# k, v and conv1 of a transformer block in passes of 256 moving columns instead of 512

**Trace summary.** How to read it: one execution, slowest core, us unless ns; L and a number is a source line. 1 busy time by engine, 2 the same in 40 slices (tenths; PEclk the granted TensorE clock), 3 DMA queues, 4 the chain that set the end, 5 groups by cost and what they waited for, 6 DMA issues and landing times.

```text
span 187.0 us, 3489 instructions
## 1 busy us (share of the span) xinstructions
PE 182.0 (97%) x1346; PEld 171.4 (92%) x1346; DVE 140.6 (75%) x278; ACT 113.9 (61%) x224; POOL 32.4 (17%) x36
## 2 busy tenths in 40 slices
PE   7899999999999999999999999999999999999994
PEld 7899998999999898989988999888998999999993
DVE  0759565969698555983981996999884995898994
ACT  4297449967472895672387378999796633622220
POOL 3370050140611200000002000201130200020571
DMA  5976769737200000000000000000000001101106
GB/s 214 375 309 208 245 238 394 268 114 241 101 0 4 0 0 0 4 0 0 0 4 0 0 0 4 4 0 0 4 0 0 4 0 56 56 4 50 62 5 224
DMA packets 5200, 14.91 MB, mean 80 GB/s; under 512 B 704, under 2 KB 960, under 8 KB 5184
## 3 DMA queue, kind: packets, MB, share of 16 engines
q1 hardware_dynamic: 5184, 14.69, 22.0%
HBM read 12.59 MB, written 2.10 MB: 79 GB/s over the span
## 4 chain that ended last, share of the span: by engine, by line
PE 89%; DVE 4%; DMA 2%; ACT 2%; POOL 1%; issue 1%; SPq 0%; DVEq 0%
PE ps L290 18%; PE ps L292 18%; PE ps L291 18%; PE ps L348 7%; PE ps L429 4%; PE ps L433 4%; PE ps L431 4%; PE ps L455 4%; PE ps L317 2%; PE ps L321 2%; PE ps L393 2%; PE ps L494 2%; DMA u<-lead 2%; PE ps L310 2%; POOL r L964 1%; PE ps L405 1%
## 5 line engine op out<-in xcount | busy, mean ns | idle before, releaser
L659 ACT ACTIVATE xhi_ring<-x_ring 128x512 fp32r<-128x512 f32 (+1 forms) x36 | 27.3, 771 | 7.8 <-DMA x_ring<-lead 2.9
L290 PE MATMUL ps<-wtok_hi,xhi_ring 128*128 128x256 f32 x96 | 26.9, 280 | 0.0
L291 PE MATMUL ps<-wtok_hi,xlo_ring 128*128 128x256 f32 x96 | 26.6, 277 | 0.0
L292 PE MATMUL ps<-wtok_lo,xhi_ring 128*128 128x256 f32 x96 | 26.6, 277 | 0.0
L659 ACT ACTIVATE xn_hi<-ps 128x512 fp32r<-128x512 f32 x24 | 13.1, 593 | 11.7 <-PE ps L348 11.7
L796 ACT ACTIVATE x_ring<-ps,vecs 128x512 f32<-128x512 f32 x16 | 11.0, 685 | 14.2 <-PE ps L292 14.0
L290 PEld LDWEIGHTS ps<-wtok_hi,xhi_ring 128*128 128x128 f32 x96 | 18.0, 188 | 0.0
L292 PEld LDWEIGHTS ps<-wtok_lo,xhi_ring 128*128 128x128 f32 x96 | 18.0, 188 | 0.0
L291 PEld LDWEIGHTS ps<-wtok_hi,xlo_ring 128*128 128x128 f32 x96 | 18.0, 188 | 0.0
L290 PE MATMUL ps<-c_hi,xhi_ring 128*128 128x256 f32 x64 | 17.9, 280 | 0.0
L291 PE MATMUL ps<-c_hi,xlo_ring 128*128 128x256 f32 x64 | 17.7, 277 | 0.0
(11 more groups left out here) (144 smaller groups left out, 539.0 us busy)
## 6 DMA issues: line engine op xcount, KB each, us to landing
x_ring<-x SPq DMA_DIRECT2D x12, 512.0 KB, 4.7
out<-h SPq DMA_DIRECT2D x7, 256.0 KB, 2.0
x_ring<-lead SPq DMA_DIRECT2D x3, 512.0 KB, 7.0
wtok<-conv_w SPq DMA_DIRECT2D x2, 512.0 KB, 4.7
wtok<-qkv_w SPq DMA_DIRECT2D x1, 768.0 KB, 6.5
x_ring<-lead SPq DMA_DIRECT2D x2, 256.0 KB, 3.7
k<-lead SPq DMA_DIRECT2D x1, 512.0 KB, 4.3
x_ring<-chan SPq DMA_DIRECT2D x1, 512.0 KB, 3.8
```

The costliest lines, as they stand in the source:

```text
L290: nc.tensor.matmul(bank_ap, w_hi, m_hi_, start=first, stop=False)
L291: nc.tensor.matmul(bank_ap, w_lo, m_hi_, start=False, stop=False)
L292: return nc.tensor.matmul(bank_ap, w_hi, m_lo_, start=False, stop=last)
L659: nc.scalar.activation(dst, src, ACT.Copy).then_inc(done, 1)
```

**Old kernel.**

| what | value |
|---|---|
| time, median of 3 runs (lowest to highest) | 189.33 us (189.17 to 189.36) |
| time of the profiled execution | 188.7 us |
| its span in the trace | 187.0 us |
| granted TensorE clock, mean | 1.0 of full speed |
| PE (TensorE matmul) busy | 182.0 us, 97%, 1346 instructions |
| PEld (TensorE weight load) busy | 171.4 us, 92%, 1346 instructions |
| DVE (VectorE) busy | 140.6 us, 75% |
| ACT (ScalarE) busy | 113.9 us, 61% |
| POOL (GpSimd) busy | 32.4 us, 17% |

**Reference program.**

```python
def rmsnorm(x, scale):
    norm = jnp.linalg.norm(x, axis=-1, keepdims=True)
    return x * (scale * (x.shape[-1] ** 0.5 + EPS) / norm)

h = einsum('bhid,oi,od->bho', x, weighted_sum, weight)      # token mixer
y = layernorm(h)
qkv = einsum('bnc,fc->bnf', rmsnorm(y, scale1), qkv_w)       # 256 -> 3 * 256
q, k, v = the three parts, in 16 heads of 16
q, k = exp(-0.5 * q * q), exp(-0.5 * k * k)
kv = einsum('bhnd,bhne->bhde', k, v)
z = 1.0 / (einsum('bhnd,bhd->bhn', q, k.sum(2)) + 1e-06)
out = einsum('bhnd,bhde,bhn->bhne', q, kv, z)
y = y + gamma * (out @ proj_w.T + proj_b)
hdd = gelu(rmsnorm(y, scale2) @ conv1_w.T + conv1_b)         # 256 -> 512
h = h + y + gamma * (hdd @ conv2_w.T + conv2_b)              # 512 -> 256
h = h + real(ifft(fft(layernorm(h)) @ w_freq)) + bias
```

**Change tried.** The six passes of 512 columns that filled a bank become twelve of 256: first six for columns 0 to 255 of the bank (k; or the first two token tiles in conv1), then six for columns 256 to 511 (v; or the last two token tiles). The stationary operands are the same, each now used for two passes that do not follow one another. The bank's semaphore still comes from the last pass alone. `split_mm` is the three matmuls of a split product, and `pair_cols(p)` is columns 256p to 256p + 255.

```diff
                 if j < TT:
                     rows = slice(j * P, (j + 1) * P)
-                    for c in range(CH):
-                        nc.tensor.matmul(ps[:, bank, :], xn_hi[:, b, c, rows], qkv_hi[:, c, C:3 * C],
-                                         start=(c == 0), stop=False)
-                        nc.tensor.matmul(ps[:, bank, :], xn_hi[:, b, c, rows], qkv_lo[:, c, C:3 * C],
-                                         start=False, stop=False)
-                        mm = nc.tensor.matmul(ps[:, bank, :], xn_lo[:, b, c, rows], qkv_hi[:, c, C:3 * C],
-                                              start=False, stop=(c == CH - 1))
+                    for part in range(2):
+                        wc = slice((part + 1) * C, (part + 2) * C)
+                        for c in range(CH):
+                            mm = split_mm(ps[:, bank, part * C:(part + 1) * C], xn_hi[:, b, c, rows], xn_lo[:, b, c, rows],
+                                          qkv_hi[:, c, wc], qkv_lo[:, c, wc], c == 0, c == CH - 1)
...
-                for c in range(CH):
-                    cols = slice(j * P, (j + 1) * P)
-                    mm = split_mm(ps[:, CONV1_BANKS[n % 2], :], c1_hi[:, c, cols], c1_lo[:, c, cols],
-                                  xn_hi[:, b, c, :], xn_lo[:, b, c, :], c == 0, c == CH - 1)
+                for p in range(PAIRS):
+                    for c in range(CH):
+                        cols = slice(j * P, (j + 1) * P)
+                        mm = split_mm(ps[:, CONV1_BANKS[n % 2], pair_cols(p)], c1_hi[:, c, cols], c1_lo[:, c, cols],
+                                      xn_hi[:, b, c, pair_cols(p)], xn_lo[:, b, c, pair_cols(p)], c == 0, c == CH - 1)
                 mm.then_inc(c1_done, 1)
```

**Outcome.** Slower: a run takes 0.52% more time than it did.

The changed kernel takes 190.45 us (median of 11 runs, 189.99 to 191.25) against 189.36 us (11 runs, 188.48 to 189.84). The ratio is 1.0052 with a 95% interval of 1.0032 to 1.0072, that is 0.6 to 1.4 us more: slower by half a per cent. (The ratio is taken over all runs; the two medians alone would give 1.0058.)

What follows compares the result with a forecast made beforehand. The prediction took TensorE to bound the kernel through distances between starts of passes. Its 192 replaced passes summed to between -0.3 and +0.2 us, no change it could name, so it expected 189.3 us, range 188.4 to 190.4 us.

Steps and rivals of the forecast that it cites:

- TensorE sets the time: Whole kernel: TensorE is busy for 97% of the span and holds 89% of the chain that ended last.
- the moved columns stay the same: k, v and conv1: 192 passes of 512 columns become 384 of 256, with 192 weight loads added.
- no consumer starts sooner: k, v and conv1: no semaphore comes earlier than the end of the bank; no size given.
- the pair of short passes set equal to the long one: k, v and conv1: two 256-column passes cost 1.6 ns less to 1.3 ns more than one of 512.
- two paces: Passes throughout the kernel: a quicker and a slower pace, about 4 ns apart per pass; which one follows was left open.
- The way to a slower end: Short passes, attention and conv2 fall to the slower pace: 1.7 us more, 191.0 us; chance of slower by over 0.2%: 0.28.

**Why the prediction was wrong.**

The forecast was no change, 189.3 us, at most 190.4; measured were 190.45 us, slower by 0.5%. It said that TensorE sets the time, that the moved columns stay the same and that no consumer starts sooner. All of that holds: TensorE is busy for 97% of the span before and after, and the two stretches that hold the change are 0.79 us longer without new idle time on TensorE.

**The step that failed is the pair of short passes set equal to the long one, within either of two paces.** The forecast compared short and long passes that stood next to each other in the kernel before (226.7 against 228.3 ns in attention and k and v, 234.3 against 233 ns in attention and conv1) and summed the 192 replaced passes to between -0.3 and +0.2 us. Measured, they cost 0.42 us: k and v went from 22.59 to 23.15 us, conv1 from 23.02 to 22.88 us. The comparison took for granted that the short passes would take the pace of the attention next to them. In k and v they all took the slower one, 117.8 ns apart or 235.6 ns a pair, where the long ones had stood 225 to 237 ns apart, 229.7 on average. A nearer row lay in the kernel before: q is made from the same tiles in passes of 256 columns. A bank of q, two of k and v, and what follows:

```profile
67.36 0.28 PE L290 MATMUL ps<-qkv_hi,xn_hi 128*128 128x256 f32 x1
...
68.77 0.40 PE L429 MATMUL ps<-qkv_hi,xn_hi 128*128 128x512 f32 x1
...
70.15 0.39 PE L429 MATMUL ps<-qkv_hi,xn_hi 128*128 128x512 f32 x1
...
71.53 0.72 PE L455 MATMUL ps<-v,k 128*128 128x129 f32 x5
```

The bank of q takes 1.41 us, each of the others 1.38 us. An estimate from these rows, 16 banks times 0.03 us, gives 0.5 us for k and v.

**The main cause of the longer time is the slower pace of 256-column passes, in two places.** In k and v it is the split passes themselves, +0.56 us. Behind conv1 it is passes that the change leaves alone: conv1 became cheaper, but the conv2 and filter blocks between its banks run 117.6 ns apart instead of about 114, and conv2 grew by 0.44 us and the filter by 0.20 us, 0.64 us together. The sum of the forecast held nothing for them. Against this stand gains of 0.28 us in q and 0.14 us in conv1; attention lost 0.10 us in one place and won 0.10 us in another. With k and v alone split, the stretch from their first pass to the first of conv1 grew from 58.07 to 58.46 us and the stretch behind kept its 66.46 us; with conv1 alone split, the stretch behind grew from 66.46 to 66.86 us. These are the two parts of the whole change.

The link from conv1 to conv2 is shown by a kernel in which only every second one of the last ten conv1 banks is split: twelve conv2 passes took 1.41 to 1.42 us behind each of the five split banks and 1.37 to 1.38 us behind each of the five whole ones, in turns, within one execution.

**The way to a slower end was named, but held to be the less likely one.** The forecast had it that the short passes fall to the slower pace and take attention and conv2 with them: 0.6 us in k and v and 1.1 us in passes elsewhere, for 191.0 us. That is what happened, with k and v at the full 0.56 us but 0.64 us elsewhere, and with the gains in q and conv1 that this sum did not have. In the kernel before, three of the four attention blocks and the last conv2 and filter passes were at the slower pace already, and the attention behind conv1 went the other way.

**That an added pass costs a fixed amount is not the reason.** Splitting only the ten conv1 banks that alternate with conv2 adds 60 passes and 0.53 us, splitting five of them 30 passes and 0.45 us, splitting all sixteen 96 passes and 0.40 us, and splitting only the first six 36 passes and -0.09 us.

**What the traces say of the reason.** The weight loads' share of the span rose from 92% to 97%, so hardly any time is left in which TensorE moves columns and loads nothing. The trace of the changed kernel, weight loads, first at the quicker pace, then at the slower:

```profile
137.24 0.19 PEld L292 LDWEIGHTS ps<-xn_lo,c_hi 128*128 128x128 f32 x1
...
137.93 0.19 PEld L292 LDWEIGHTS ps<-c_lo,xhi_ring 128*128 128x128 f32 x1
```

The passes that these loads serve, and the pass ahead of each:

```profile
137.24 0.28 PE L291 MATMUL ps<-xn_hi,c_lo 128*128 128x256 f32 x1
137.35 0.28 PE L292 MATMUL ps<-xn_lo,c_hi 128*128 128x256 f32 x1
...
137.93 0.28 PE L291 MATMUL ps<-c_hi,xlo_ring 128*128 128x256 f32 x1
138.04 0.28 PE L292 MATMUL ps<-c_lo,xhi_ring 128*128 128x256 f32 x1
```

Load and earlier pass start together, and the next pass 0.11 us behind. With conv1 in passes of 128 and 384 columns, the narrow ones stood 112 ns apart, and so did their loads, while the 384-column ones stood 173 ns apart; passes of 512 stand about 230 ns apart. From the last two, 128 more columns cost 57 ns, and an estimate for 256 columns is 116 ns. So at 256 columns two limits lie within some 4 ns of each other, the 112 ns from load to load and the 116 ns of the columns, where at 512 they lie 118 ns apart. That this is why the short passes have two paces is an inference and was not tested.

The Trainium skill, page "TensorE: Matmul & The Clock Gate", section "Back-to-back issue gap", says that in a stream of loads and matmuls the spacing is set by both. This case's trace agrees for passes of 128 columns, whose 112 ns hardly differ from the 113.3 ns of 256. The section's formula for a single gap, N / 2.4 + 2.5 ns, would make each added pass cost 2.5 ns, an estimate of 0.5 us for 192 of them. The trace has 113.3 or 117.8 ns where the formula has 109.2, and about 230 ns where it has 215.8, and the cost does not go by the count of passes; here the measurement decides.

What stays open is what picks the pace at the start of a block. It is not the operands, since the same conv2 block has either; not the width of the last passes alone, since behind six passes of 384 columns six of ten conv2 blocks were quick and four slow; and not the count of passes. Nor does a block simply keep the pace of the one before. In the changed kernel most passes within the conv1 banks stand 113 to 114 ns apart, and the conv2 blocks behind them 118; and behind the last filter block, at the slower pace, conv2 is back at the quicker one:

```profile
171.13 0.28 PE L290 MATMUL ps<-m_hi,xn_hi 128*128 128x256 f32 x1
...
172.54 0.28 PE L290 MATMUL ps<-c_hi,xhi_ring 128*128 128x256 f32 x1
...
172.88 0.28 PE L290 MATMUL ps<-c_hi,xhi_ring 128*128 128x256 f32 x1
```

The twelve filter passes take 1.41 us (117.6 ns each), and three conv2 passes 0.34 us (113 ns each).

**What to carry to other kernels.**

Where TensorE sets the time, sum distances between starts over whole stretches of a trace, and take the price of a new pass from passes with the same operands and width. At 256 columns of fp32r the weight loads are under way as much of the time as the passes, so a split to half the width should bring something for it (a consumer that starts sooner), which this one, with its semaphore on the last pass, does not. A change of pass width can also alter the pace of unchanged passes behind it, so the blocks behind the edit have to be measured too. When the effect is below the scatter of single times, lengths of stretches between two landmarks of the trace, which repeated here within 0.07 us, tell parts of a change apart. A sum over one engine's work should keep changed and unchanged passes apart: k, v and q together show +0.29 us, which hides +0.56 and -0.28 us.

**What the runs showed of the hardware.**

- Unchanged fp32r passes of 256 columns run at one of two steady distances, 113.3 or 117.8 ns, at a granted clock of 1.00. A block of twelve took 1.36 or 1.41 us, and the choice mostly repeated from execution to execution: the two kernels with all of conv1 split agree in every conv2 block within 0.01 us.
- Where conv1 banks and conv2 blocks take turns, whether the bank is in passes of 512 or of 256 columns sets the pace of the conv2 block behind it: one bank of six long passes brought conv2 back from 1.41 to 1.37 us. A filter block right behind a conv2 block always had that block's pace. It is no general rule of neighbours, since conv2 behind a filter block at 1.41 us came out at 113.5 ns a pass.
- Passes of 128 fp32r columns, each with its own weight load, stand 112 ns apart, nearly as far as passes of 256 (113.3 or 117.8 ns). Their loads stand 112 ns apart too, and each pass starts 60 ns behind its load; at 256 columns it starts 110 or 115 ns behind.
